# First attention of a gated cross-attention kernel: scores over 32 partitions a group in pairs, values rotating over the four column strips

### Which function is being tuned?

```python
# x, ctx: (16, 128, 128) float32; Wq, Wk, Wv, Wo: (128, 128)
def _L0_xattn_ref(query, key, value, Wq, bq, Wk, bk, Wv, bv, Wo, bo):
    Q = (query @ Wq.T + bq).reshape(B, S, H, dk).transpose(0, 2, 1, 3)   # H = 16, dk = 8
    K = (key @ Wk.T + bk).reshape(B, S, H, dk).transpose(0, 2, 1, 3)
    V = (value @ Wv.T + bv).reshape(B, S, H, dk).transpose(0, 2, 1, 3)
    scores = jnp.einsum('bhqd,bhkd->bhqk', Q, K) / jnp.sqrt(jnp.float32(dk))
    attn = jax.nn.softmax(scores, axis=-1)
    out = jnp.einsum('bhqk,bhkd->bhqd', attn, V)
    out = out.transpose(0, 2, 1, 3).reshape(B, S, D)
    return out @ Wo.T + bo

x = x + jnp.tanh(g_xattn[0]) * _L0_xattn_ref(_layernorm(x), ctx, ctx, ...)
x = x + jnp.tanh(g_ffn[0]) * _L0_ffn_ref(_layernorm(x), ...)
x = x + jnp.tanh(g_xattn[1]) * _L1_xattn_ref(_layernorm(x), ctx, ctx, ...)
x = x + jnp.tanh(g_ffn[1]) * _L1_ffn_ref(_layernorm(x), ...)
```

### What was edited?

The scores of group g take only partitions 32g to 32g+31 of the query and of the masked keys, so the zero-filled copies of the query go: ACT writes the query tile with one activation in place of four. Scores are issued two groups at a time, of batch b+1 in step 1 (groups 2, 3) and of batch b+2 in step 3 (groups 0, 1). The values of a batch are no longer interleaved with its steps: all sixteen matmuls follow one another in step 0 of the next batch, the inner loop going over the four groups, so that consecutive matmuls write different partitions (column strips) of `o_ps`. `pT` has eight tiles in place of two, and the semaphore of the values counts once a batch.

```diff
-            qT = [t.sb(f"qT{i}", [128, U, S]) for i in range(2)]
+            qT = [t.sb(f"qT{i}", [128, S]) for i in range(2)]
...
-        pT = [t.sb(f"pT{i}", [128, G, S]) for i in range(2)]
+        pT = [t.sb(f"pT{i}", [128, G, S]) for i in range(2 * U if first else 2)]
...
                 if first:
-                    nc.tensor.matmul(sc_ps[g % SB][:, :, :].rearrange("p a b -> p (a b)"), qT[q][:, g, :],
-                                     kT[q][:, :, :].rearrange("p a b -> p (a b)"), start=True, stop=True).then_inc(sc_made, 1)
+                    strip = slice(32 * g, 32 * g + 32)
+                    nc.tensor.matmul(sc_ps[g % SB][:, :, :].rearrange("p a b -> p (a b)"), qT[q][strip, :],
+                                     kT[q][strip, :, :].rearrange("p a b -> p (a b)"), start=True, stop=True).then_inc(sc_made, 1)
                     return
...
                 if first:
-                    if g == 0 and not (isinstance(b, int) and b == 0):
+                    if not (isinstance(b, int) and b == 0):
                         pe.wait_ge(o_ready, b)
                     for hh in range(G):
-                        mm = nc.tensor.matmul(o_ps[32 * g:32 * g + 32, 0, :],
-                                              v[q][:, hh, g, :, :].rearrange("p a b -> p (a b)"),
-                                              pT[g % 2][:, hh, :], start=(hh == 0), stop=(hh == G - 1))
+                        for u in range(U):
+                            mm = nc.tensor.matmul(o_ps[32 * u:32 * u + 32, 0, :],
+                                                  v[q][:, hh, u, :, :].rearrange("p a b -> p (a b)"),
+                                                  pT[U * q + u][:, hh, :], start=(hh == 0), stop=(hh == G - 1))
...
                         turn_probs(i, par, g)
                         if g:
-                            values(i, par, 0, g - 1)
+                            if not first:
+                                values(i, par, 0, g - 1)
                         elif has_before:
                             values(i, par, -1, U - 1)
...
-                        if g < U - 1:
+                        if first:
+                            if g == 1 and has_next:
+                                scores(i, par, 1, 2)
+                                scores(i, par, 1, 3)
+                            if g == 3 and not is_last:
+                                scores(i, par, 2, 0)
+                                scores(i, par, 2, 1)
+                        elif g < U - 1:
                             if has_next:
                                 scores(i, par, 1, g + 1)
                         elif not is_last:
                             scores(i, par, 2, 0)
-                            if not first:
-                                project_q(i, par, 2, 3)
+                            project_q(i, par, 2, 3)
...
                 if first:
                     if not (isinstance(i, int) and i == 0 and ahead == 0):
                         act.wait_ge(sc_made, U * (b - 1))
-                    for u in range(U):
-                        r = 32 * u
-                        last = nc.scalar.activation(qT[q][r:r + 32, u, :], q_ps[r:r + 32, 0, :], ACT.Identity,
-                                                    bias=bq[r:r + 32, :], scale=-scale)
-                    last.then_inc(q_ready, 1)
+                    nc.scalar.activation(qT[q][:, :], q_ps[:, 0, :], ACT.Identity, bias=bq[:, :], scale=-scale).then_inc(q_ready, 1)
                     return
...
             def take_pT(i, par, g):
                 b, q = batch(i, par)
                 dve.wait_ge(pT_made, U * b + g + 1)
-                if g >= 2 or not (isinstance(b, int) and b == 0):
-                    dve.wait_ge(o_made, U * b + g - 1)
-                nc.vector.tensor_copy(pT[g % 2][:, :, :], t_ps[g % TB][:, :, :]).then_inc(pT_ready, 1)
+                if not (isinstance(i, int) and i == 0):
+                    dve.wait_ge(o_made, b - 1)
+                nc.vector.tensor_copy(pT[U * q + g][:, :, :], t_ps[g % TB][:, :, :]).then_inc(pT_ready, 1)
...
             if first:
-                for q in range(2):
-                    last = nc.vector.memset(qT[q][:, :, :], 0.0)
-                last.then_inc(zeros_set, 1)
-
```

More of the change, by code:

```diff
@@ L416, in _ @@
                 nc.tensor.matmul(y_ps[:, 0, :], bv[:, :], wo[:, 0, :], start=True, stop=True).then_inc(bv_made, 1)
-                pe.wait_ge(zeros_set, 3)
+                pe.wait_ge(zeros_set, 2)
                 for par in range(2):
@@ L448, in _ @@
             scores(0, 1, 0, 0)
+            if first:
+                scores(0, 1, 0, 1)
             pair(0, True, False)
@@ L477, in take_v @@
                 if not (isinstance(i, int) and i == 0 and par + ahead < 2):
-                    act.wait_ge(o_made, U * (b - 1))
+                    act.wait_ge(o_made, (1 if first else U) * (b - 1))
                 if first:
@@ L550, in _ @@
                 act.wait_ge(weights, 16 * NW)
-                act.wait_ge(zeros_set, 3)
+                act.wait_ge(zeros_set, 2)
                 act.wait_ge(bq_ready, 1)
@@ L672, in take_v @@
                 if not (isinstance(i, int) and i == 0 and par + ahead < 2):
-                    dve.wait_ge(o_made, U * (b - 1))
+                    dve.wait_ge(o_made, b - 1)
                 out, src = masked_v(q)
@@ L690, in take_o @@
                 b, q = batch(i, par, ahead)
-                dve.wait_ge(o_made, U * b + g + 1)
+                dve.wait_ge(o_made, (b if first else U * b + g) + 1)
                 if not (isinstance(i, int) and i == 0 and par + ahead < 2):
@@ L757, in _ @@
             if first:
-                dve.wait_ge(zeros_set, 3)
+                dve.wait_ge(zeros_set, 2)
             dve.wait_ge(rstd_ready, 1)
```

### What did one profiled run look like?

One profiled execution on the slowest core, in us unless ns is written; L12 is line 12 of the kernel. 1 busy time (PEld: TensorE's weight loads), 2 busy tenths in 40 slices (PEclk: granted clock), 3 DMA queues, 4 the chain that ended last, 5 costly groups with the idle time before them and its releaser, 6 DMA issues. The chain is left out here.

```text
span 745.2 us, 15951 instructions
## 1 busy us (share of the span) xinstructions
PE 622.9 (84%) x4546; PEld 508.6 (68%) x4547; DVE 361.7 (49%) x941; ACT 404.4 (54%) x1542; POOL 292.3 (39%) x297
## 2 busy tenths in 40 slices
PE   1999999999699729999078999999999998500996
PEld 1566666666467529999077888888888886500895
DVE  3466666666544103443336655665555653360453
ACT  1777667767143304343048677777677774220563
POOL 3644454444306734445345322222222222234344
PEclk9999999999859959999578999999999999555999
DMA  3011111013061121221401010110101130013231
GB/s 85 3 51 51 46 49 49 9 44 115 9 173 33 52 60 52 68 66 57 122 12 47 5 48 5 51 46 4 46 4 49 47 119 1 9 37 118 62 98 47
DMA packets 32362, 38.17 MB, mean 51 GB/s; under 512 B 7104, under 2 KB 24896, under 8 KB 31776
## 3 DMA queue, kind: packets, MB, share of 16 engines
q1 hardware_dynamic: 28544, 29.33, 13.9%
q0 software_dynamic: 3776, 8.31, 3.1%
HBM read 29.32 MB, written 13.92 MB: 58 GB/s over the span
## 5 line engine op out<-in xcount | busy, mean ns | idle before, releaser
L607 POOL TENSOR_TENSOR att_probs<-att_probs,att_inv 128x512 f32<-128x512 f32 x128 | 133.0, 1040 | 261.1 <-DVE att_inv L687 261.1
L511 ACT ACTIVATE att_probs<-att_probs,att_low 128x128 f32<-128x128 f32 x256 | 99.0, 392 | 0.0
L511 ACT ACTIVATE att_probs<-att_sc_ps,att_low 128x128 f32<-128x128 f32 x256 | 90.2, 373 | 5.3 <-DVE att_low L661 4.2
L664 DVE SCALAR_TENSOR_TENSOR att_probs<-att_sc_ps,att_bias 128x512 f32<-128x512 f32 x64 | 44.2, 690 | 80.4 <-PE att_sc_ps L325 70.8
L335 PEld LDWEIGHTS att_t_ps<-kept_ident,att_probs 128*128 128x128 f32 x512 | 61.9, 142 | 25.9 <-issue 25.9
L335 PE MATMUL att_t_ps<-kept_ident,att_probs 128*128 128x128 f32 x512 | 77.8, 275 | 0.6 <-DVE att_pT L682 0.6
L1101 ACT ACTIVATE ffn_xt<-ffn_bank 128x128 f32<-128x128 f32 x62 | 17.2, 278 | 104.7 <-PE ffn_bank L1021 104.7
L1033 PE MATMUL ffn_bank<-ffn_xt,ffn_upw 128*128 128x128 f32 x496 | 70.5, 287 | 2.1 <-ACT ffn_xt L1101 1.5
L1150 POOL DMA_INDIRECT slots<-ffn_rowbuf,ffn_slot x48 | 48.9, 1019 | 55.9 <-ACT ffn_rowbuf L1078 21.3
L325 PE MATMUL att_sc_ps<-att_ctxT,att_qT 128*128 128x128 f32 x512 | 69.9, 280 | 0.5 <-DVE att_probs L664 0.5
L661 DVE TENSOR_REDUCE att_low<-att_sc_ps 128x4 f32<-128x512 f32 x64 | 44.2, 690 | 52.0 <-PE att_sc_ps L321 52.0
(11 more groups left out here) (164 smaller groups left out, 1092.9 us busy)
## 6 DMA issues: line engine op xcount, KB each, us to landing
kept_wup<-in_up SPq DMA_DIRECT2D x16, 256.0 KB, 3.0
kept_wdn<-in_down SPq DMA_DIRECT2D x16, 256.0 KB, 3.3
ffn_xin<-slots SPq DMA_DIRECT2D x23, 128.5 KB, 2.2
ffn_xin<-slots SPq DMA_DIRECT2D x39, 65.0 KB, 1.8
slots<-in_padding SPq DMA_DIRECT2D x8, 260.0 KB, 3.8
slots<-in_padding SPq DMA_DIRECT2D x8, 257.0 KB, 3.9
att_ctxT<-in_ctxT SPq DMA_DIRECT2D x32, 64.0 KB, 1.8
ffn_z<-outs SPq DMA_DIRECT2D x8, 256.0 KB, 4.4
```

The source lines that it names most:

```text
L511: last = nc.scalar.activation(p[:, hh, :], src[:, hh, :], ACT.Exp, bias=low[U * q + g][:, hh:hh + 1], scale=-1.0, accum_out=total[U * q + ...
L607: nc.gpsimd.tensor_tensor(p, p, wide(inv[U * q + g][:, :], S), ALU.mult).then_inc(probs_ready, 1)
L664: nc.vector.scalar_tensor_tensor(out=p, in0=sc_ps[g % SB][:, :, :], scalar=-scale, in1=rows(bias[q][:, :], G), op0=ALU.mult, op1=ALU.add). ...
```

### What were the times without the change?

| | us |
|---|---|
| median of 3 runs | 746.09 (745.5 to 746.14) |
| span of the profiled execution | 745.2 |
| PE busy | 622.9 (84%) |
| ACT busy | 404.4 (54%) |
| DVE busy | 361.7 (49%) |
| POOL busy | 292.3 (39%) |

### Faster or slower?

The kernel now needs 5.8% less time.

The changed kernel takes 702.21 us (median of 4 runs, 701.54 to 704.25) against 746.12 us (745.5 to 747.35): a ratio of 0.9416, 95% interval 0.9398 to 0.9435. It is 43.9 us faster. The profiled execution took 701.72 us, its span is 699.9 us.

What follows compares the result with a forecast made beforehand. The prediction took the PE to bound the first attention: its work falls 10.9 - 2.5 - 1.4 = 7.0 us, with waits 8.2 us a batch. Fifteen batches gain 40 us, giving 706 us, range 695 to 724.

Steps and rivals of the forecast that it cites:

- That column strips overlap: First attention's values: sixteen matmuls over four column strips take about 1.5 us a batch in place of 4.0.
- That row strips overlap: First attention's scores: if a pair overlaps as columns do, four matmuls fall from 3.4 to about 2.0 us a batch.
- That three engines would be near 7 us, and the batch 8.2 us: First attention: PE 7.0, ACT 6.8, DVE 6.84 us; with transpose bank and query waits, 8.2 us a batch.
- That ACT's three saved activations count: Query write in the first attention: four 360 ns activations become one, ACT falls from 7.9 to 6.8 us a batch.
- The sum: First attention, about 31 to 198 us: some fifteen batches, 15 x (10.9 - 8.2) = 40 us gained.
- The way to the other side: First attention: row strips don't overlap, idle gaps bring PE to 1.2 GHz; over 12 us a batch, about 765 us; slower 0.06.

### Why was the prediction right?

**The cause.** The kernel is 43.9 us faster (746.1 to 702.2 us) mainly because matmuls that use different strips of the PE's array run side by side, and because in the first attention the PE was what set the pace: it was busy for all of the 10.94 us of a batch, at full clock. Now a batch takes 7.65 us. The scores' part (32 partitions a group, in pairs, one ACT write), put alone into the kernel before, gave 9.90 us a batch and 735.2 us. The rest of the change, the values in one run over four column strips, takes it from 9.90 to 7.65 us, three quarters of the gain of the kernel. The values hold the PE 1.0 us a batch in place of 4.0, and waits of 0.8 us that are new give part of that back. Alternating the strips from one matmul to the next is worth 1.12 of the 2.25 us: with the same run ordered group by group a batch took 8.77 us and the kernel 719.3 us. In that order the values hold the PE 2.4 us, so they still overlap in part.

**That column strips overlap** was read before the change from the second attention, where values that alternate between two strips took 0.66 us in place of 1.06. It held, and further than I put it: sixteen matmuls over four strips hold the PE 1.0 us, and I had said 1.5. So I had put the saving at 2.5 us, and it was 3.0.

**That row strips overlap** stood in no row, and was the prediction's open point. It held too: a pair takes 1.13 to 1.21 us at full clock, and 1.98 with both on one strip, where a batch at full clock took 9.0 us, 1.35 more. I had put the four scores at 2.0 us a batch. The pairs measured 2 x 1.06 = 2.1 us, but the work on either side of a pair became 0.16 us longer, 0.3 us a batch, so the saving of the PE was 1.0 us and not 1.4. This error and the one on the values cancel, which was luck: I had said 7.0 us of PE work, and it is 6.83. The Trainium skill, TensorEngine Tiling (Array Packing), section Tiling Modes, Key Properties, says that a change of the tiling mode, unlike a change of tile, drains the TensorE. The 0.10 us ahead of a pair and the 0.06 us behind it agree with that, though no run here took the mode's change away by itself.

**That three engines would be near 7 us, and the batch 8.2 us.** The engines came out at 6.8 (PE, with overlaps), 6.5 (DVE) and 6.6 us (ACT); I had 7.0, 6.8 and 6.8. That no engine would be busy all of the time was right. But the batch is 0.55 us shorter than I said, and on the PE's account 0.17 of that is its work and 0.38 the waits: I had put 1.2 us of them on top of the PE's 7.0, with no row to size them, and they are 0.82. The same page of the Trainium skill, section PSUM Bottleneck, says that tiling speeds up the TensorE and not the evacuation of PSUM, which may then become the bottleneck; the trace agrees in so far as the PE waits 0.67 us a batch for DVE's copy of the transposes, and ACT and DVE are now busy 86% and 84% of the time.

**That ACT's three saved activations count.** They do, now that the PE has been relieved: with the four writes put back into the changed kernel it took 713.8 us, 0.90 us a batch more. That is close to the 1.1 us of work less the wait of 0.3 us for the lowest values, which is gone there.

**The sum.** 15 x 2.7 = 40 us was close to 43.9, and part of that is luck, because two errors met: the gain in a batch is 3.29 us, 49 us in fifteen, and about 4.7 us were given back at the start, where the matmuls of the changed kernel ran at half speed until 42 us and those of the kernel before until 28 us. I had not thought of the start. How long it lasts looks to be in part chance: the kernel with the values group by group, the same for the PE up to there, was at full speed from 35.8 us on.

**The way to the other side** that I named was row strips that don't overlap, with the clock at its lower level, 765 us. It did not come about, the granted clock was 1.00 through the steady state. But the danger was real, though not from idle gaps, as I had it: with both scores of a pair on one strip the granted clock fell to about 0.6 in the attention while the PE was busy 93 to 97% of the time, a batch took 13.7 us and the kernel 782.7 us, 5% slower than before. In the changed kernel the PE idles 0.8 us of 7.65, and the clock stayed up.

**What stays open** is what exactly sets the 7.65 us. No engine is busy for all of it. On ACT 6.59 us of work and 0.76 us of waiting for the PE's transpose and projection of the query are 7.35 us, and the wait of 0.30 us for the lowest values is the rest; with the four writes put back that wait is gone, and ACT with its two waits for the PE makes up the batch. What causes the 0.30 us is not shown. I took the whole for one ring of waits (exponentials, copy of the key, transpose of the query, second pair of scores, lowest values, probability copy, first pair of scores). With the pair put ahead of the transpose, and ACT's two copies behind the exponentials, the pair came 0.45 us sooner, but the other pair then waited for the query, a batch took 7.89 us and the kernel 705.2 us. Whether the cut link by itself would have paid, with the query's copy left where it was, wasn't tried.

### What carries over to other kernels?

Where the PE sets the pace and its matmuls use 32 rows or 32 columns, place neighbouring matmuls on different strips and issue them one after another: here sixteen matmuls of 32 columns took the time of four. Scores over 32 rows that share a strip were the worst of both: a pair took 1.98 us in place of 1.13, and next to the densely issued values the clock fell as well. Here, with three engines busy 84 to 89% of a batch, moving one link of waits only made another, so look at every wait that the move lengthens before trying it.

### What did the runs show of the hardware?

- Matmuls on other column strips overlap without alternating: sixteen in group order took 2.46 us, not four times 0.99, with six to eight records in flight in place of three. Alternating is still better: 1.08 us.
- The granted clock did not follow the PE's busy share here. With the PE busy 93 to 97% of each stretch of 20 us from 80 to 200 us it was 0.59 to 0.67 where scores used one row strip and values ran over four column strips at once. With the PE busy 88 to 91% of each stretch and the scores over two strips at a time it was 1.00. With scores on one strip but values group by group (2.46 us in place of 1.08) it was 1.00 from 60 to 140 us, with the PE again busy 93%, and a batch was shorter, 10.37 us against 13.7: less overlap, more speed. Why the clock fell in the one and not in the other no run shows.
- At the start every kernel with the 32-partition scores reached full speed later than the kernel before, by the durations of the records: between 36 and 49 us against 28. Kernels that had given the PE the same instructions up to there differ by 6 us (35.8 against 42 us), so part of it looks like chance, with one execution of each profiled.
- Next to a pair of 32-partition matmuls the PE's other work took 0.16 us longer, 0.10 ahead of it and 0.06 behind, by the pair at 109.25 us of the kernel with the scores' part alone against the same places in the kernel before.
